# Scores on four tiles of the array and batches of 16 slots in a fused attention and feed-forward layer

### What does this kernel compute?

```python
p = patches(x)                                       # (128, 16, 768)
h = concat([p @ W.T + b + pos_emb, txt], axis=1)     # (128, 48, 256)

y = layernorm(h) @ W_qkv + b_qkv                     # (128, 48, 768)
y = y.reshape(128, 16, 48, 48)                       # 16 "heads", a plain reshape
q, k, v = split(y, 3, axis=-1)                       # each (128, 16, 48, 16)
qk = einsum('bhse,bhte->bhst', q, k) * 512 ** -0.5
attn = softmax(qk + causal_mask)                     # rows of 48
sa = einsum('bhst,bhte->bhse', attn, v)
h = h + sa.reshape(128, 48, 256) @ W_out + b_out

x = layernorm(h); xn = (x - mean(x)) / sqrt(var(x) + 1e-3) * gamma + beta
w_q = clip(round(w / (mean(abs(w)) + 1e-5)), -1, 1)
g = max(abs(xn))                                     # over the whole tensor
h = h + (clip(xn * 128 / g, -128, 128) @ w_q) * (g * mean(abs(w)) / 128)
```

### What was edited?

A batch now holds 16 slots in both score banks, 32 pairs, and there are four batches in an iteration. The four products of one slot take q and k from four groups of 32 rows: rows 0 and 32 write columns 0 to 47 in banks 0 and 1, rows 64 and 96 write columns 64 to 111 in banks 0 and 1, and the four high parts come before the four low ones. The products with v take rows 0 or 64 and write columns 0, 32, 64 and 96 of one bank, four in turn. VectorE, GpSimd and ScalarE handle a batch in one instruction each where there were two; Sm and mx are single buffers now, Pr keeps two. Turning and the products with v stay eight in an iteration. Each engine's order of work is another.

```diff
--- before.py
+++ after.py
-        mx = [sb(f"mx{i}", [P, SLOTS]) for i in range(2)]
-        Pr = [sb(f"Pr{i}", [P, SLOTS, SP2]) for i in range(2)]
+        Sm = sb("Sm", [P, 2 * SLOTS, S])
+        mx = sb("mx", [P, 2 * SLOTS])
+        Pr = [sb(f"Pr{i}", [P, 2 * SLOTS, SP2]) for i in range(2)]
         PT = [sb(f"PT{i}", [P, 4, 2 * S]) for i in range(2)]
...
-        def pe_scores(pe, s, par, t, part, prev):
-
-            c, hh = t % 4, t // 4
-            if part != 1:
-                if t == 0:
-                    pe.wait_ge(qk_t, after(s, 6, 6))
-                if t >= 2 or prev:
-                    pe.wait_ge(s_ev, after(s, 8, t - 1))
-            for slot in range(SLOTS) if part is None else range(4 * part, 4 * part + 4):
-                for v in range(2):
-                    g = 16 * hh + 8 * (slot % 2) + 2 * (slot // 2) + v
-                    for low in range(2):
-                        mm = nc.tensor.matmul(psS[t % 2][64 * v:64 * v + S, slot, 0:S],
-                                              qT16[par][32 * c:32 * c + 32, g * S:(g + 1) * S],
-                                              kT16[par][32 * c:32 * c + 32, g * S:(g + 1) * S, 1 - low],
-                                              start=(low == 0), stop=(low == 1))
-            if part != 0:
-                mm.then_inc(s_mm, 1)
+        def pe_scores(pe, s, par, d, prev):
+
+            if d == 0:
+                pe.wait_ge(qk_t, after(s, 6, 6))
+            if d >= 1 or prev:
+                pe.wait_ge(s_ev, after(s, 4, d))
+            for kk in range(SLOTS):
+                g = SLOTS * d + kk
+                for low in range(2):
+                    for v in range(2):
+                        for hu in range(2):
+                            rows = slice(32 * (2 * v + hu), 32 * (2 * v + hu) + 32)
+                            mm = nc.tensor.matmul(psS[hu][64 * v:64 * v + S, kk, 0:S],
+                                                  qT16[par][rows, g * S:(g + 1) * S],
+                                                  kT16[par][rows, g * S:(g + 1) * S, 1 - low],
+                                                  start=(low == 0), stop=(low == 1))
+            mm.then_inc(s_mm, 1)
...
         def pe_turn(pe, us, up, un):
 
-            pe.wait_ge(s_exp, after(us, 8, un + 1))
+            pe.wait_ge(s_exp, after(us, 4, un // 2 + 1))
             if un > 0 or not (us == 0):
                 pe.wait_ge(p_ev, after(us, 8, un))
             for k in range(4):
-                mm = nc.tensor.transpose(psP[:, k, :], Pr[un % 2][:, 2 * k:2 * k + 2, :].rearrange("p a b -> p (a b)"),
+                mm = nc.tensor.transpose(psP[:, k, :], Pr[un // 2 % 2][:, 8 * (un % 2) + 2 * k:8 * (un % 2) + 2 * k + 2, :].rearrange("p a b -> p (a b)"),
                                          ident[:])
             mm.then_inc(p_mm, 1)
 
         def pe_values(pe, us, up, un):
 
-            c, hh = un % 4, un // 4
             pe.wait_ge(p_ev, after(us, 8, un + 1))
             if un == 0:
                 pe.wait_ge(v_ev, after(us, 4, 4))
-            if c == 0 and not (us == 0 and hh == 0):
+            if un % 4 == 0 and not (us == 0 and un == 0):
                 pe.wait_ge(o_ev, half_count(us, un))
+            bank = psO[un % 4 // 2]
             for kk in range(4):
+                at = (4 * (un % 2) + kk) * S
                 for v in range(2):
-                    g = c * 16 + (4 * hh + kk) * 2 + v
                     for hu in range(2):
-                        mm = nc.tensor.matmul(psO[hu][32 * c:32 * c + D + 1, (2 * kk + v) * S:(2 * kk + v + 1) * S],
-                                              vT[up][64 * hu:64 * hu + S, g, :],
+                        o = 64 * v + 32 * hu
+                        mm = nc.tensor.matmul(bank[o:o + D + 1, at:at + S],
+                                              vT[up][64 * hu:64 * hu + S, 32 * v + 4 * un + kk, :],
                                               PT[un % 2][64 * hu:64 * hu + S, kk, S * v:S * v + S],
                                               start=True, stop=True)
             mm.then_inc(o_mm, 1)
...
-        def act_exp(act, s, t):
-
-            act.wait_ge(s_sub, after(s, 8, t + 1))
-            nc.scalar.activation(Pr[t % 2][:, :, 0:S], Pr[t % 2][:, :, 0:S], ACT.Exp).then_inc(s_exp, 1)
+        def act_exp(act, s, d):
+
+            act.wait_ge(s_sub, after(s, 4, d + 1))
+            nc.scalar.activation(Pr[d % 2][:, :, 0:S], Pr[d % 2][:, :, 0:S], ACT.Exp).then_inc(s_exp, 1)
...
-                src = A_bank(par, 9 + q)[0:S, :].rearrange("p (e b u w) -> p u b w e", e=4, u=2, w=8)
+                src = A_bank(par, 9 + q)[0:S, :].rearrange("p (e v u w) -> p u v w e", e=4, v=2, u=2)
                 for hu in range(2):
-                    dst = vT[par][64 * hu:64 * hu + S, :, 4 * q:4 * q + 4].rearrange("p (b w) e -> p b w e", w=8)
+                    dst = vT[par][64 * hu:64 * hu + S, :, 4 * q:4 * q + 4].rearrange("p (v w) e -> p v w e", v=2)
                     a = nc.scalar.activation(dst, src[:, hu], ACT.Copy)
...
-        def pool_less(pool, s, t, prev):
-
-            pool.wait_ge(s_max, after(s, 8, t + 1))
-            if t >= 2 or prev:
-                pool.wait_ge(p_mm, after(s, 8, t - 1))
-            nc.gpsimd.tensor_tensor(Pr[t % 2][:, :, 0:S], Sm[t % 2][:],
-                                    mx[t % 2][:].unsqueeze(2).to_broadcast([P, SLOTS, S]),
-                                    ALU.subtract).then_inc(s_sub, 1)
+        def pool_less(pool, s, d, prev):
+
+            pool.wait_ge(s_max, after(s, 4, d + 1))
+            if d >= 2 or prev:
+                pool.wait_ge(p_mm, after(s, 8, 2 * d - 2))
+            dst = Pr[d % 2][:, :, 0:S].rearrange("p (k u) s -> p u k s", u=2)
+            src = Sm[:].rearrange("p (u k) s -> p u k s", u=2)
+            top = mx[:].rearrange("p (u k) -> p u k", u=2).unsqueeze(3).to_broadcast([P, 2, SLOTS, S])
+            nc.gpsimd.tensor_tensor(dst, src, top, ALU.subtract).then_inc(s_sub, 1)
...
 
-        def dve_scores(dve, s, t, prev):
-
-            dve.wait_ge(s_mm, after(s, 8, t + 1))
-            if t >= 2 or prev:
-                dve.wait_ge(s_sub, after(s, 8, t - 1))
-            nc.vector.scalar_tensor_tensor(Sm[t % 2][:], psS[t % 2][:, :, 0:S], unscale,
-                                           mask[:].unsqueeze(1).to_broadcast([P, SLOTS, S]),
+        def dve_scores(dve, s, d, prev):
+
+            dve.wait_ge(s_mm, after(s, 4, d + 1))
+            if d >= 1 or prev:
+                dve.wait_ge(s_sub, after(s, 4, d))
+            scores = pairs[0][:].rearrange("p b (a w) -> p (b a) w", w=SP2)
+            nc.vector.scalar_tensor_tensor(Sm[:], scores[:, :, 0:S], unscale,
+                                           mask[:].unsqueeze(1).to_broadcast([P, 2 * SLOTS, S]),
                                            ALU.mult, ALU.add).then_inc(s_ev, 1)
-            dve.wait_ge(s_ev, after(s, 8, t + 1))
-            nc.vector.tensor_reduce(mx[t % 2][:], Sm[t % 2][:], AX.X, ALU.max).then_inc(s_max, 1)
```

More of the change, by code:

```diff
@@ L100, in build @@
         vT = [sb(f"vT{i}", [P, 64, D + 1]) for i in range(2)]
-        Sm = [sb(f"Sm{i}", [P, SLOTS, S]) for i in range(2)]
-        mx = [sb(f"mx{i}", [P, SLOTS]) for i in range(2)]
-        Pr = [sb(f"Pr{i}", [P, SLOTS, SP2]) for i in range(2)]
+        Sm = sb("Sm", [P, 2 * SLOTS, S])
+        mx = sb("mx", [P, 2 * SLOTS])
+        Pr = [sb(f"Pr{i}", [P, 2 * SLOTS, SP2]) for i in range(2)]
         PT = [sb(f"PT{i}", [P, 4, 2 * S]) for i in range(2)]
@@ L254, in pe_iteration @@
             if cur:
-                pe_scores(pe, s, par, 0, None, prev)
+                pe_scores(pe, s, par, 0, prev)
+            if emb:
+                pe_embed(pe, s + 2, par, 1)
+            if s >= 2:
+                pe_turn_norm(pe, s - 2, 0)
             if prev:
                 pe_turn(pe, s - 1, 1 - par, 7)
[L258 to L264, removed]
             if nxt:
@@ L269, in pe_iteration @@
                 pe_values(pe, s - 1, 1 - par, 7)
+            if s == 0:
+                pe.wait_ge(s_abs, 1)
+                pe_rows(pe, "mean")
             if cur:
-                pe_turn(pe, s, par, 0)
+                pe_scores(pe, s, par, 1, prev)
+            if nxt:
+                pe_project(pe, s + 1, 1 - par, 0, 0)
             if s >= 2:
@@ L274, in pe_iteration @@
             if cur:
-                pe_scores(pe, s, par, 2, 0, prev)
-                pe_scores(pe, s, par, 2, 1, prev)
+                pe_turn(pe, s, par, 0)
             if nxt:
-                pe_project(pe, s + 1, 1 - par, 0, 0)
                 pe_project(pe, s + 1, 1 - par, 0, 1)
@@ L281, in pe_iteration @@
                 pe_values(pe, s, par, 0)
[L282 to L285, removed]
                 pe_turn(pe, s, par, 1)
-                pe_scores(pe, s, par, 3, 1, prev)
             if prev:
@@ L290, in pe_iteration @@
             if nxt:
-                pe_project(pe, s + 1, 1 - par, 1, 1)
```

(112 more changed lines are left out.)

### What did one profiled run look like?

The page is one execution under the profiler, slowest core; times in us unless marked ns, Lnnn a source line. Parts: engine busy times, 40 slices in busy tenths (PEclk is TensorE's granted clock), DMA queues, the critical chain, the costliest instruction groups (busy, mean ns, idle before and its releaser), DMA issues.

```text
span 595.5 us, 23836 instructions
## 1 busy us (share of the span) xinstructions
PE 543.6 (91%) x10406; PEld 425.5 (71%) x10406; DVE 480.9 (81%) x936; ACT 347.7 (58%) x669; POOL 259.5 (44%) x313
## 2 busy tenths in 40 slices
PE   3479999999999999999999999999999998875697
PEld 3236777777777777777777777877777777753585
DVE  3757888888888888888888888889898978634697
ACT  0233757575767676676758484848585768451221
POOL 0142736363646454554546464646454554220000
PEclk9678999999999999999999999999999999866699
DMA  7211010101010101010101001010000000000144
GB/s 248 78 45 55 4 56 3 56 2 56 4 55 3 55 3 57 2 56 3 47 13 39 20 24 36 12 47 7 25 3 12 2 3 4 4 1 1 53 185 186
DMA packets 11847, 23.28 MB, mean 39 GB/s; under 512 B 2144, under 2 KB 5856, under 8 KB 11744
## 3 DMA queue, kind: packets, MB, share of 16 engines
q1 hardware_dynamic: 11744, 21.77, 10.9%
HBM read 13.37 MB, written 6.29 MB: 33 GB/s over the span
## 4 chain that ended last, share of the span: by engine, by line
PE 67%; DVE 12%; issue 9%; ACT 5%; POOL 3%; DMA 1%; SPq 1%; POOLq 0%; DVEq 0%; ACTq 0%
PE psA L440 14%; PE psO L401 11%; PE psS L372 8%; PE psPC L385 8%; PE psA L415 6%; PE psPC L481 6%; ACT vT L608 3%; POOL Pr L686 3%; DVE kT L908 3%; PE psS L1169 2%; DVE qT L908 2%; PE psPC L469 2%; PE psA L426 2%; PE psA L453 2%; DVE mx L817 2%
## 5 line engine op out<-in xcount | busy, mean ns | idle before, releaser
L686 POOL TENSOR_TENSOR Pr<-Sm,mx 128x384 f32<-128x384 f32 x128 | 106.2, 830 | 199.4 <-DVE mx L817 199.4
L440 PE MATMUL psA<-wq,hT 128*128 128x384 f16 x576 | 109.4, 333 | 1.5 <-DVE hT L831 1.5
L591 ACT ACTIVATE PT<-psPC 128x384 f32<-128x384 f32 x128 | 62.7, 490 | 80.4 <-PE psPC L385 80.0
L401 PE MATMUL psO<-PT,vT 48*17 48x48 f32 x4096 | 107.0, 206 | 2.7 <-ACT PT L591 2.7
L401 PEld LDWEIGHTS psO<-PT,vT 48*17 48x17 f32 x4096 | 90.2, 95 | 22.3 <-ACT PT L591 13.0
L385 PE MATMUL psPC<-ident,Pr 128*128 128x128 f32 x512 | 82.1, 284 | 2.3 <-ACT PT L591 1.2
L597 ACT ACTIVATE Pr<-Pr 128x384 f32<-128x384 f32 x128 | 66.9, 523 | 28.0 <-POOL Pr L686 27.8
L813 DVE SCALAR_TENSOR_TENSOR Sm<-psS,small,mask 128x384 f32<-128x384 f32 x128 | 76.5, 597 | 7.0 <-PE psS L372 5.6
L372 PEld LDWEIGHTS psS<-kT,qT 32*48 32x48 f16 x4096 | 63.9, 96 | 24.9 <-issue 19.2
L372 PE MATMUL psS<-kT,qT 32*48 32x48 f16 x4096 | 80.6, 180 | 0.1
L440 PEld LDWEIGHTS psA<-wq,hT 128*128 128x128 f16 x576 | 53.5, 99 | 35.1 <-issue 3.0
(11 more groups left out here) (103 smaller groups left out, 748.5 us busy)
## 6 DMA issues: line engine op xcount, KB each, us to landing
xp<-x_patches SPq DMA_DIRECT2D x16, 384.0 KB, 3.6
out<-H SPq DMA_DIRECT2D x16, 384.0 KB, 2.3
H<-txt_whole SPq DMA_DIRECT2D x16, 240.0 KB
H<-emb SPq DMA_DIRECT2D x32, 40.0 KB
tw_sb<-tok_w SPq DMA_DIRECT2D x1, 768.0 KB, 5.0
O<-w_qkv SPq DMA_DIRECT2D x1, 768.0 KB, 6.8
H<-emb SPq DMA_DIRECT2D x16, 48.0 KB
bq_sb<-b_qkv SPq DMA_DIRECT2D x1, 384.0 KB, 8.2
```

The lines of the kernel that those rows point to most:

```text
L401: mm = nc.tensor.matmul(psO[hu][32 * c:32 * c + D + 1, (2 * kk + v) * S:(2 * kk + v + 1) * S], vT[up][64 * hu:64 * hu + S, g, :], PT[un % ...
L440: mm = nc.tensor.matmul(A_bank(par, 3 + 2 * r + ch)[:, 0:384], hT16[:, hw, k, r * P:(r + 1) * P], wq16[:, ww, k, ch * 384:(ch + 1) * 384], ...
L591: nc.scalar.activation(PT[un % 2][:].rearrange("p k (v s) -> p k v s", v=2), psP.rearrange("p k (v s) -> p k v s", v=2)[:, :, :, 0:S], ACT ...
L686: nc.gpsimd.tensor_tensor(Pr[t % 2][:, :, 0:S], Sm[t % 2][:], mx[t % 2][:].unsqueeze(2).to_broadcast([P, SLOTS, S]), ALU.subtract).then_in ...
```

### How fast was the old version?

| what | value |
|---|---|
| time, median of 3 runs | 594.8 us (594.25 to 596.61) |
| time of the profiled execution, and its span | 597.31 us, 595.5 us |
| mean granted TensorE clock, as a share of full speed | 0.951 |
| TensorE matmul busy | 543.6 us, 91% |
| VectorE busy | 480.9 us, 81% |
| ScalarE busy | 347.7 us, 58% |
| GpSimd busy | 259.5 us, 44% |

### What did the forecast say?

TensorE was taken as the limit: a 30.8 us iteration less 3.9 us of its work, with 1.5 to 2 us of waiting given back, makes 28.6 us. Over about 15 iterations that saves 33 us: 562 us, 8 in 10 between 536 and 592.

### Faster or slower?

Change in run time: -5.2%.

The changed kernel takes 565.2 us (median of four runs, 563.6 to 565.5), the kernel before 595.7 us beside it: a ratio of 0.948, 95% interval 0.945 to 0.9515. It is 30.5 us faster.

What follows compares the result with a forecast made beforehand.

Steps and rivals of the forecast that it cites:

- The size of TensorE's relief: Mid-kernel score and value products: four tiles cut them to 10 and 16 ns, near 3.9 us less TensorE work an iteration.
- 16 ns as the rate of a score product on its tiles: Score products before the change: 0.51 us for 32, 16 ns each, read as 1.3 products overlapping.
- VectorE's saving: VectorE's two score operations: four merged batches save about 1.4 us an iteration, from 26.9 to 25.4 us.
- What was given back: Each iteration: 1.5 to 2 us of new waiting, from the merged batch's longer way and VectorE's and GpSimd's last links.
- the longer way of a merged batch from scores to exponential: Merged batch with one buffer for two: each link up to twice as long, part of the 1.5 to 2 us waiting.
- The other side: Iterations: no more array overlap, 1 us more TensorE waiting each, ending near 608 us; slower by over 0.5%: chance 0.14.
- The sum of 28.6 us for an iteration: Mid-kernel iteration after relief, VectorE's saving and new waiting: 28.6 us, 2.2 us less than 30.8.
- Its 33 us for all iterations: Whole kernel: 2.2 us less in each of about 15 iterations, 33 us in all, giving 562 us.

### Why was the prediction right?

**The main cause.** TensorE set the pace of the kernel before, busy for 99 us of each 100, and the change made its small products (scores and products with v) quicker by running four of them on four tiles of the array, and in longer runs: 10.4 us in each iteration became 6.05, and 3.4 of these 4.3 us came with the tiles. When the changed kernel was given the old products back, and nothing else (its heads then come out in other places), it took 593.6 us against 565.2 changed and 595.4 to 595.7 before. So 28.4 of the 30.5 us hang on the products by these medians; by the traces it is 1.8 of the 2.2 us of an iteration. New orders, batches of 16 slots and single buffers are worth 2 us by themselves, or some 6 by the traces, and that with 0.9 us less of TensorE work in an iteration, which the longer batches bring.

**The size of TensorE's relief.** The prediction took 10 ns for a score product and 16 for a value product, 3.9 us less in an iteration. The trace shows 9.5 and 13.3 to 14.4 ns, and 4.3 us less. That step was a little low but right in kind. One part of it came about in another way than was said: the prediction read 16 ns as the rate of a score product on its tiles, where part of it was a fixed cost of each run. With the score products in their old places and the batch doubled, 64 took 0.84 us where two runs of 32 take 1.02. In all, scores fell from 4.3 us to 2.44; 0.9 us of that came with longer runs (four runs of 64 in place of ten shorter ones) and 0.9 with the four tiles.

**VectorE's saving.** It was put at 1.4 us in an iteration and was 1.3, but it carries little of the time: with each merged operation split in two again, on all three engines, the kernel took 567.9 us, 2.7 us more. The split put back 0.8 of the 1.3 us of VectorE.

**What was given back.** The prediction took 1.5 to 2 us of new waiting in an iteration; the trace has 4.3 - 2.2 = 2.1 us not gained, 1.5 of it as idle time of TensorE that was not there before. Another 0.4 us lies in the products of the patches, two groups of six: they took 1.30 us each before and 1.53 and 1.49 now, the first behind a wait and the second behind a run of scores. The size was about right, the reason was in the main not. The prediction blamed the longer way of a merged batch from scores to exponential. The largest wait was for ScalarE, which copies the turned v out of the two PSUM banks that TensorE fills in turn: 6.2 of TensorE's 12.6 idle us in 200, where it was 1.3 before. With half of each of these copies left out, 1.0 us less of ScalarE in an iteration, the period of an iteration fell from 28.5 to 27.9 us and the kernel took 553.2 us, 12 less (8.8 by the spans of the profiled executions). Only then does the chain that the prediction had named set the pace, 7.95 us from an iteration's last scores to the next one's first.

The copies themselves are no longer than before, 408 ns against 410. What is new is their place: in the kernel before ScalarE begins them 0.7 us after TensorE begins to turn v (312.54 against 311.80 us), in the changed one 1.8 us after (294.21 against 292.43), and the high parts of q and k, which stood behind them, now stand ahead of them in its order. Whether moving them forward would do what halving them did was not tried.

The Trainium skill, "TensorEngine Tiling (Array Packing)", PSUM Bottleneck, says that after a fourfold speedup of TensorE by tiling the copying out of PSUM may become the limit. This trace agrees in part: there are two copies of 408 ns for each bank, which TensorE fills in about 0.5 us, but what they take out is v as turned, and not the output of the products on tiles.

**What the prediction lacked.** It gave the new orders no term of their own and counted the merged batches' longer way as a cost. Orders and batches together were what let the gain through. In the kernel before, with its old orders and value products on four tiles (its scores were not moved), 2.4 us less of TensorE work in an iteration brought 7.9 us, 0.6 us in the period, because VectorE then released TensorE's next work too late: the last turned k, and the bank that v is turned into. In the changed kernel a difference of 2.0 us in the same small products, between old products at 593.6 us and four tiles for the scores with two for the value products at 572.0, is worth 21.6 us, 1.2 us in the period. Which of the moves in the order, or the merged waits, does this was not tried one by one.

**The other side.** The way to 608 us, with 1 us more of waiting in an iteration (15 of them would give 610), needed an array that overlaps no more than before. It overlapped more, and even then the changed orders and batches were not slower: with the old products they took 593.6 us.

The sum of 28.6 us for an iteration met 28.5, and that was in part luck, from two errors that offset: relief 0.4 us too small, and 0.4 us too little given back. Its 33 us for all iterations met 33.9; the 2.8 us that the end of the kernel lost again stand nowhere in it.

### What carries over to other kernels?

Where a trace shows one engine at 99% and the next at 87%, price what the change frees on the first, do not expect all of it (here half came through, 2.2 of 4.3 us in an iteration), and look in the order of the others for the wait that ends next. Relief and order have to be tried together: half of the relief alone (the value products) gave 8 us here, orders and batches alone 2 to 6, all together 30. A merge that saves instructions on an engine with slack is worth little by that saving, about 3 us here; it also gave TensorE longer runs, 0.9 us less work in an iteration.

### What did the runs show of the hardware?

- Four tiles against two, same counts: f32 value products of 48 columns took 24.7 ns on two row halves (from rows 0 and 64) in the same 32 columns of two banks, 20 ns on two row halves in different columns of one bank, and 14.4 ns with four in turn, all as means of a run of 32. The difference between the first two was not expected; whether the columns or the banks make it was not tried. The f16 score products show none: with the doubled batch, 64 took 0.84 us in one group of 32 rows and two column halves, and 0.84 us with a row group for each half.
- A run of small products has a price besides its products. In the kernel before, 16 and 32 score products took 0.31 and 0.51 us, and 64 in the old places took 0.84. The step from 32 to 64 gives 10.3 ns for each product and 0.18 us besides, the step from 16 to 32 gives 12.5 ns and 0.11 us, so the fixed part is an estimate of 0.1 to 0.2 us. The turning of probabilities behind it pays too: in the kernel before it took 0.59 us behind small products and 0.44 us behind a projection on the whole array, as these two pieces of its chain of waits show.

```profile
288.74 0.51 PE psS L372 x32
289.25 0.59 PE psPC L385 x4
...
298.14 1.08 PE psA L440 x6
299.22 0.44 PE psPC L385 x4
```

The Trainium skill, "TensorEngine Tiling (Array Packing)", Key Properties, says that changing the tiling mode drains the TensorE. The extra 0.15 us at such a change agrees with it.
